# An attention and convolution kernel: weights loaded four groups deep by two engines, an earlier release of GpSimd, and another order of ScalarE's copies

**Profiler page.** The page is one execution under the profiler, slowest core; times in us unless marked ns, Lnnn a source line. Parts: engine busy times, 40 slices in busy tenths (PEclk is TensorE's granted clock), DMA queues, the critical chain, the costliest instruction groups (busy, mean ns, idle before and its releaser), DMA issues. The chain is left out here.

```text
span 12171.7 us, 324380 instructions
## 1 busy us (share of the span) xinstructions
PE 9072.4 (75%) x114746; PEld 6462.8 (53%) x114746; DVE 10502.3 (86%) x23897; ACT 10171.9 (84%) x11576; POOL 3003.3 (25%) x1648
## 2 busy tenths in 40 slices
PE   2775567777787877777878787777777777778775
PEld 2564345555555555555555555555555555555543
DVE  1000599999999999999999999999999999999997
ACT  2332389999999999999999998999999999989986
POOL 0000022222222222222222222222222222222221
PEclk9888889999999999999999999999999999989998
DMA  9667710000000000000000000000000000000003
GB/s 153 171 165 176 253 27 17 16 17 17 16 17 16 17 13 8 16 16 17 17 16 17 17 16 17 16 17 16 17 16 4 17 16 17 17 16 17 17 4 130
DMA packets 267537, 480.54 MB, mean 39 GB/s; under 512 B 196964, under 2 KB 197348, under 8 KB 248356
## 3 DMA queue, kind: packets, MB, share of 16 engines
q1 hardware_dynamic: 261348, 407.82, 14.0%
q0 software_dynamic: 4608, 51.38, 1.2%
HBM read 353.59 MB, written 105.50 MB: 38 GB/s over the span
## 5 line engine op out<-in xcount | busy, mean ns | idle before, releaser
L820 POOL TENSOR_TENSOR masked<-masked,shares_a 128x784 f32<-128x784 f32 x1600 | 2982.6, 1864 | 7532.0 <-DVE doubts L1072 5131.4
L1066 DVE MAX8 found<-scores 128x8 f32<-128x224 f32 x11200 | 3470.8, 371 | 152.2 <-ACT scores L967 119.3
L875 PE MATMUL psum<-ident_a,masked 128*128 128x128 f32 x19200 | 2717.0, 286 | 867.0 <-ACT turned_sb L994 835.4
L875 PEld LDWEIGHTS psum<-ident_a,masked 128*128 128x128 f32 x19200 | 2428.6, 198 | 1368.8 <-issue 1368.5
L994 ACT ACTIVATE turned_sb<-psum 128x512 f32<-128x512 f32 (+1 forms) x5600 | 2953.0, 570 | 208.2 <-PE psum L873 116.9
L967 ACT ACTIVATE scores<-psum 128x1568 f32<-128x1568 f32 x1600 | 2376.9, 1486 | 665.1 <-DVE minus_top L1105 633.9
L1105 DVE CUSTOM_DVE_ANT_0 masked<-masked,scores 128x3136 f32<-128x3136 f32 x800 | 2722.0, 3403 | 0.2 <-DVE scores L1097 0.2
L979 ACT ACTIVATE masked<-masked,minus_top 128x3136 f32<-128x3136 f32 x800 | 2358.9, 2949 | 0.0
L959 ACT ACTIVATE masked<-shares_a,own 128x3136 f32<-128x3136 f32 x800 | 2328.3, 2910 | 1.0
L873 PE MATMUL psum<-ident_a,masked 128*128 128x128 f32 (+1 forms) x10400 | 1752.4, 284 | 556.6 <-ACT turned_sb L994 526.7
L873 PEld LDWEIGHTS psum<-ident_a,masked 128*128 128x128 f32 (+1 forms) x10400 | 1102.0, 139 | 1304.1 <-issue 1240.2
(11 more groups left out here) (136 smaller groups left out, 6219.6 us busy)
## 6 DMA issues: line engine op xcount, KB each, us to landing
w_in<-in_L_conv_weight_dram SPq DMA_DIRECT2D x784, 144.0 KB, 2.8
points<-unit SPq DMA_DIRECT2D x128, 392.0 KB
shares_a<-share SPq DMA_DIRECT2D x32, 1568.0 KB
windows<-xg SPq DMA_DIRECT2D x42, 928.0 KB, 11.3
xg<-padded SPq DMA_DIRECT2D x32, 406.0 KB, 17.0
table<-table_sb SPq DMA_DIRECT2D x32, 404.2 KB
rows<-table SPq DMA_DIRECT2D x32, 396.0 KB
x_in<-in_x_dram POOLq DMA_DIRECT2D x8, 1568.0 KB, 12.6
```

The source lines that it names most:

```text
L820: nc.gpsimd.tensor_tensor(m, m, shares[:, t.half, k * width:(k + 1) * width], ALU.add).then_inc(logits_ready, 1)
L875: last = nc.tensor.matmul(out, block, ident[:], start=True, stop=True)
L1066: n = step(nc.vector.max(found[:, t.par, c, :], scores[:, t.par, c * PART:(c + 1) * PART]))
```

**Starting point.**

| what | value |
|---|---|
| profiled execution, its own time | 12,173.41 us |
| its span | 12,171.7 us |
| busy share of the span: TensorE, VectorE, ScalarE, GpSimd | 75%, 86%, 84%, 25% |
| stretch 304 to 608 us (`convolve`): TensorE busy, share of the DMA engines | 221.39 of 304 us, 0.66 |
| stretch 300 to 1,200 us: TensorE's transposes waiting for weights | 194.5 us in 86 waits, longest 14.2 us |
| L1096 on VectorE in `attend`, 800 times | 1,349 ns each |
| L994, a copy of a turned group on ScalarE, 5,600 times | 570 ns each |
| L967, a copy of half of the scores on ScalarE, 1,600 times | 1,486 ns each |
| stretch 4,000 to 6,000 us: the score copy (L967) waiting for VectorE (L1105) | 96.6 us in 131 waits |

**Task.**

```python
def _L0_conv_ref(x, weight, bias):          # unshared 3x3 convolution: own weights at every position
    patches = _unfold(x, K, STRIDE, PAD)     # B, 288, 3136
    patches = patches.transpose(0, 2, 1)
    out = jnp.einsum('bpi,opi->bop', patches, weight)   # weight (32, 3136, 288)
    out = out + bias[None, :, :]
    return out.reshape(B, C_OUT, OUT_H, OUT_W)

def _L1_conv_ref(x, W_emb, b_emb, W_att, b_att, W_conv, b_conv, gamma, beta):
    pts = x.reshape(b, c, n).transpose(0, 2, 1)
    p = jax.lax.stop_gradient(pts)
    p = p / jnp.maximum(jnp.linalg.norm(p, axis=1, keepdims=True), 1e-12)
    dist = _pairwise_distance(p)             # 3136 x 3136 for each image
    _, nn_idx = jax.lax.top_k(-dist, K)      # K = 16
    nbr = pts[bidx, nn_idx]
    e = pts @ W_emb + b_emb
    e_n = nbr @ W_emb + b_emb
    cat = jnp.concatenate([jnp.broadcast_to(e[:, :, None, :], e_n.shape), e_n], axis=-1)
    logits = jax.nn.leaky_relu(cat @ W_att + b_att, negative_slope=0.1)
    attn = jax.nn.softmax(logits, axis=2)
    agg = jnp.sum(nbr * attn, axis=2)
    hfeat = jnp.concatenate([pts, agg], axis=-1)
    y = hfeat @ W_conv + b_conv
    ...                                      # batch norm over all points, relu, + pts

x = x + _L0_conv_ref(_gn(x), L0_conv_weight, L0_conv_bias)      # x is (32, 32, 56, 56), fp32
x = x + _L1_conv_ref(_gn(x), ...)
```

**Modification.** There are three parts. In `convolve` the weights get four buffers instead of two; SyncE issues the loads of the first two quarters of each group and GpSimd those of the other two, each with semaphores of its own; the windows of the next row are issued in the middle of the row. In `attend` GpSimd's second piece waits for `doubt_ready` instead of `doubts_in`. And ScalarE copies turned group 0 ahead of the first half of the scores, and no longer behind it.

```diff
--- before.py
+++ after.py
@@ -136,13 +136,14 @@
 
 
     SLOTS = 4
+    DEEP = 4
     AHEAD = 2
     CHUNKS = W // (2 * SLOTS)
     KC = K * C
     with ExitStack() as stack:
         enter = stack.enter_context
         windows = enter(nc.sbuf_tensor("windows", [KC, 2, PER, BATCH * WP], FP32))
-        w_in = enter(nc.sbuf_tensor("w_in", [P, 2, SLOTS, IN_DIM], FP32))
+        w_in = enter(nc.sbuf_tensor("w_in", [P, DEEP, SLOTS, IN_DIM], FP32))
         w_turned = enter(nc.sbuf_tensor("w_turned", [KC, 4, K * P], FP32))
         conv_sb = enter(nc.sbuf_tensor("conv_sb", [P, BATCH, QN], FP32))
         ident = enter(nc.sbuf_tensor("ident_c", [P, P], FP32))
@@ -151,8 +152,8 @@
         ident_ready = enter(nc.semaphore("c_ident"))
         win0 = enter(nc.semaphore("c_win0"))
         win1 = enter(nc.semaphore("c_win1"))
-        w0 = enter(nc.semaphore("c_w0"))
-        w1 = enter(nc.semaphore("c_w1"))
+        w_loaded = [enter(nc.semaphore(f"c_w{k}")) for k in range(DEEP)]
+        w_pooled = [enter(nc.semaphore(f"c_wp{k}")) for k in range(DEEP)]
         turned = enter(nc.semaphore("c_turned"))
         wt_ready = enter(nc.semaphore("c_wt_ready"))
         multiplied = enter(nc.semaphore("c_multiplied"))
@@ -160,12 +161,14 @@
         out_stored = enter(nc.semaphore("c_out"))
         passed = enter(nc.semaphore("c_passed"))
         block = enter(nc.Block())
-        win_loaded, w_loaded = [win0, win1], [w0, w1]
+        win_loaded = [win0, win1]
         xg_rows = xg.rearrange("c h b w -> c h (b w)")
         weight_rows = weight.rearrange("o p i -> o (p i)")
 
 
-        TURN_FREE, WT_FREE, MUL_FREE, COPY_FREE = 2 * SLOTS, SLOTS, 2 * W * PER, 2
+        GROUPS_PER_LAP = 2 * W // SLOTS // DEEP
+
+        TURN_FREE, WT_FREE, MUL_FREE, COPY_FREE = DEEP * SLOTS, SLOTS, 2 * W * PER, 2
 
         def each_half(engine, body):
 
@@ -183,29 +186,43 @@
             with engine.Fori(0, QH // 2) as t:
                 for r in range(2):
                     row = t * 2 + r
-                    body(row, None, None, r, None)
+                    body(t, row, None, None, r, None)
                     for j in range(CHUNKS):
                         for u in range(2):
-                            body(row, row * W + (j * (2 * SLOTS) + u * SLOTS), j, r, u)
+                            body(t, row, row * W + (j * (2 * SLOTS) + u * SLOTS), j, r, u)
+
+        def deep(t, r, j, u):
+
+            n = (r * CHUNKS + j) * 2 + u
+            return n % DEEP, t * GROUPS_PER_LAP + (n // DEEP + 1)
+
+        def load_weights(engine, row, j, u, quarters, loaded):
+
+            first = row * W + j * (2 * SLOTS) + u * SLOTS
+            k, _ = deep(0, row % 2, j, u)
+
+            engine.wait_ge(turned, first + SLOTS)
+            for q in quarters:
+                at = (first + q * QN) * IN_DIM
+                engine.dma_start(w_in[C * q:C * (q + 1), k, :, :].rearrange("o s i -> o (s i)"),
+                                 weight_rows[:, at:at + SLOTS * IN_DIM]).then_inc(loaded[k], 16)
 
         @block.sync
         def _(sp):
-            def body(row, before, j, r, u):
-                if u is None:
-
-                    sp.wait_ge(multiplied, row * (W * PER) + W * PER)
-                    for k in range(K):
-                        sp.dma_start(windows[k:KC:K, r, :, :],
-                                     xg_rows[:, bass.ds(row + k, PER, QH), :]).then_inc(win_loaded[r], 16)
-                    return
-
-                sp.wait_ge(turned, before + SLOTS)
-                for q in range(PER):
-                    at = (row * W + j * (2 * SLOTS) + (u * SLOTS + q * QN)) * IN_DIM
-                    sp.dma_start(w_in[C * q:C * (q + 1), u, :, :].rearrange("o s i -> o (s i)"),
-                                 weight_rows[:, bass.ds(at, SLOTS * IN_DIM)]).then_inc(w_loaded[u], 16)
-
-            each_half(sp, body)
+            def load_windows(row):
+
+                sp.wait_ge(multiplied, row * (W * PER) + W * PER)
+                for k in range(K):
+                    sp.dma_start(windows[k:KC:K, row % 2, :, :],
+                                 xg_rows[:, bass.ds(row + k, PER, QH), :]).then_inc(win_loaded[row % 2], 16)
+
+            load_windows(0)
+            for row in range(QH):
+                for j in range(CHUNKS):
+                    if j == CHUNKS // 2 and row + 1 < QH:
+                        load_windows(row + 1)
+                    for u in range(2):
+                        load_weights(sp, row, j, u, (0, 1), w_loaded)
             for q in range(PER):
 
                 sp.wait_ge(copied, QN // SLOTS + COPY_FREE)
@@ -219,6 +236,10 @@
             pool.wait_ge(ident_ready, 1)
             nc.gpsimd.affine_select(out=ident[:], in_=ident[:], compare_op=ALU.not_equal, fill=1.0, base=0,
                                     pattern=[[-1, P]], channel_multiplier=1).then_inc(ident_ready, 1)
+            for row in range(QH):
+                for j in range(CHUNKS):
+                    for u in range(2):
+                        load_weights(pool, row, j, u, (2, 3), w_pooled)
 
         @block.tensor
         def _(pe):
@@ -233,18 +254,20 @@
                     last = nc.tensor.transpose(w_ps[0:KC, s, k * P:(k + 1) * P], w_in[:, u, s, k::K], ident[:])
                 last.then_inc(turned, 1)
 
-            def body(row, before, j, r, u):
+            def body(t, row, before, j, r, u):
                 if u is None:
                     gate(pe, win_loaded[r], (row - r) * (8 * K) + 16 * K, passed)
                     return
-                pe.wait_ge(w_loaded[u], (row * CHUNKS + j) * (16 * PER) + 16 * PER)
+                k_in, lap = deep(t, r, j, u)
+                pe.wait_ge(w_loaded[k_in], lap * (8 * PER))
+                pe.wait_ge(w_pooled[k_in], lap * (8 * PER))
                 for s in range(AHEAD):
-                    turn(before, s, u)
+                    turn(before, s, k_in)
 
                 pe.wait_ge(copied, (row * CHUNKS + j) * 2 + (u + 1))
                 for s in range(SLOTS):
                     if s + AHEAD < SLOTS:
-                        turn(before, s + AHEAD, u)
+                        turn(before, s + AHEAD, k_in)
 
                     pe.wait_ge(wt_ready, before + (s + 1 + WT_FREE))
                     for k in range(K):
@@ -815,7 +838,7 @@
                 width = POOL_COLS // 2
                 for k in range(2):
                     if k == 1:
-                        pool.wait_ge(doubts_in, t.count(1, 1))
+                        pool.wait_ge(doubt_ready, t.count(1, 1))
                     m = masked[:, t.ring, k * width:(k + 1) * width]
                     nc.gpsimd.tensor_tensor(m, m, shares[:, t.half, k * width:(k + 1) * width], ALU.add).then_inc(logits_ready, 1)
 
@@ -1000,11 +1023,10 @@
                     copy_turned(older, 6)
                 if tile(COPY_LAG) and tile(COPY_LAG).ends_group():
                     copy_y(tile(COPY_LAG))
-                if coming:
-                    copy_scores(coming, 0, tile(1))
                 if past:
                     copy_turned(past, 0, tile(5))
                 if coming:
+                    copy_scores(coming, 0, tile(1))
                     if coming.c == 0:
                         begin_batch(coming)
                     rise(coming, tile(RING - 1))
```

**Estimate beforehand.** The prediction took SyncE's weight issues to hold up convolve, with the DMA engines near their limit afterwards, and VectorE to pace attend. Sum: 12,180 - 180 (convolve) - 330 (attend) = 11,670 us, between 11,540 and 11,850 us.

**After the run.** New time over old: 0.9835, so faster.

The changed kernel takes 11,976.98 us, the median of 4 runs (11,973.81 to 11,981.17), against 12,176.71 us before, measured beside it: ratio 0.9835, with a 95% interval of 0.9818 to 0.9852. It is 200 us faster, where 510 us were forecast; the time lies above the range.

The account below looks back on a forecast made before the run.

Parts of the forecast that it names:

- a chance of 0.02: Whole kernel: the chance given to an unchanged time, against 0.96 for faster and 0.02 for slower.
- L1096 lasts longer the more of it lies under GpSimd's second piece, and the earlier release takes the overlap away: In attend: overlaps of 0.37 and 0.53 us give 1.21 and 1.37 us; released about 1.2 us earlier, the piece ends first.
- It then takes 0.84 us, which saves 0.51 us a tile, 408 us: In attend: L1096 falls from 1.35 to 0.84 us in each of 800 tiles, 408 us in all.
- ScalarE is then nearly as loaded as VectorE, and 0.1 us a tile is given back: In attend: ScalarE at 12.0 us a tile against VectorE's about 12.4; giving back 0.1 us a tile leaves 330 us.
- ScalarE's new order lets the score copy wait for TensorE's group 0, in exchange for copying it while VectorE still masks: In attend: this trade, with ScalarE's load, costs 0.1 us a tile; at worst VectorE's waits add 230 us.
- In `convolve` 180 of some 220 us of idle time go, as the DMA engines then come close to their limit: In convolve: buffers, mid-row windows and split issues hide most weight waits, saving 180 us; DMA engines, 0.66 busy, near their limit.
- The issue of loads: In convolve: SyncE's 0.88 us per weight issue, 3.5 us a group, about matches TensorE's time and holds up the loop.

**Why the prediction was wrong.**

The main cause of the gain is GpSimd's earlier release: with it alone the kernel took 12,016.4 us instead of 12,174.0, 158 of the 200 us, as VectorE's threshold step on the low 1,568 columns (L1096) no longer overlaps GpSimd's piece and takes 1.01 us instead of 1.35. The direction was right; the sum, 510 us, was 2.5 times too large, and the time outside the range. A difference of under 2% counts as the same, so the measured 1.65% falls where the prediction put a chance of 0.02. Step by step:

**L1096 lasts longer the more of it lies under GpSimd's second piece, and the earlier release takes the overlap away.** Right. In 800 tiles it now takes 1.005 to 1.037 us; in the tile read, the released piece ended at 6012.03 us and the instruction began at 6012.38. The Trainium skill, page "SBUF — State Buffer", section "Who interferes with whom", states that VectorE and GpSimd share one pair of ports and that this is an exclusive lock. The trace agrees: in all 785 tiles before the change in which the two overlapped, by 0.52 us in the mean, the instruction ended 0.83 to 0.85 us after GpSimd's piece.

**It then takes 0.84 us, which saves 0.51 us a tile, 408 us.** Wrong in size: 1.01 us, 0.34 us a tile, 271 us. The 0.84 us were the tail from the end of GpSimd's piece to the end of an instruction that had already begun. An instruction that starts free takes 1.01 us, so by subtraction about 0.17 us of it had passed beneath GpSimd's piece. This mis-sized term accounts for 137 us of the miss.

**ScalarE is then nearly as loaded as VectorE, and 0.1 us a tile is given back.** The term was too small, and its mechanism only in part the one named. Of the 271 us, `attend` kept 153, so 118 us were given back, 0.15 us a tile. On VectorE they are its idle time ahead of MAX8, which rose from 128 to 200 us over `attend`, and some 45 us in which a MAX8 that waits no longer starts inside the instruction before it. By the clock they divide in another way. Tiles with TensorE at its full clock (2.4 GHz) throughout took 12.51 us instead of 12.76: 0.25 of the 0.34 us, so about 70 us were lost there. The tiles touched by the half clock (1.2 GHz) took 67 us more than that, against 30 us before, another 37 us lost. The first part is not the new order's doing alone: with GpSimd's release alone, the same wait for ScalarE came at the second half of the scores (494 late tiles instead of 85), and the kernel gained 158 us. With ScalarE's 2.91 us activation cut in half, tiles at TensorE's full clock took 12.36 us instead of 12.51, so ScalarE does hold them in part.

**ScalarE's new order lets the score copy wait for TensorE's group 0, in exchange for copying it while VectorE still masks.** The trade was seen, and its price was not. At TensorE's full clock the new order alone is better: a tile takes 12.68 us instead of 12.76. But with it alone TensorE ran at the half clock for 1,736 us of `attend` (1,043 before), the tiles that this touched cost 204 us instead of 30, and the kernel became 113 us slower. In the spell that was read, the score copy came late because it stood behind group 0. With some of TensorE's groups turned twice, so that it idled less, the same order was 76 us faster than before. The clock was left out of the prediction, although the profile showed it at 0.95 in that stage. Beside the earlier release the order costs next to nothing, since the two effects cancel: tiles at the full clock fell from 12.57 to 12.51 us, some 40 us, and the touched ones cost 67 us instead of 20. The release and the change of `convolve`, each alone, gained 158 and 48 us, together 206, and the whole change 200. The Trainium skill, page "TensorE: Matmul & The Clock Gate", section "What's actually happening", states that the clock is set by how busy TensorE has been recently. The two runs with added work agree: the time at the half clock fell from 1,736 to 424 us and from 608 to 331 us.

**In `convolve` 180 of some 220 us of idle time go, as the DMA engines then come close to their limit.** Wrong: 43 us went in the traces, and with this part alone the kernel gained 48 us. The wait for weights did vanish, as said (194.5 us between 300 and 1,200 us before, none after). But the DMA engines were no limit: their share was 0.66 and 0.62 from 304 to 912 us before and 0.65 after. Two losses were missing from the sum. TensorE's program there is written out, and its instructions come in 16 KB blocks; these were 8.2 and 8.6 us apart during a window transfer and 4.4 us in the median, and TensorE's 40 stops of over 1 us between 300 and 1,100 us each ended 2.3 to 3.5 us after a block began. So its idle time fell by 73 us only, from 231 to 159. And the half clock, which before had fallen mostly on idle time, now fell on work (154 of 201 us, against 63 of 198), and the same matmuls took 727 us instead of 698. With the windows cut to a thirty-second from the third row on, `convolve` took 774 us instead of 886: TensorE was idle for 83 us less, and its matmuls took 28 us less, at the half clock for 68 instead of 201 us. So it is shown that the long stops hang on the window transfers; that late blocks are the link rests on the times at which they begin. The issue of loads, which the prediction named as a limit, was none: with all loads issued by SyncE `convolve` took 890 us, and SyncE waited for TensorE in half of the time.

So the forecast of 510 us ends at 200 by three terms: 137 us from the tail taken for the whole instruction, 137 us in `convolve` (180 forecast, 43 found), and about 40 us more handed back in `attend` (118 instead of 78).

What stays open: what sets off each fall of TensorE's clock, and so why it was lower with ScalarE's new order and with less work on ScalarE; one fall was read, after 1.81 us without work. Which part of the change of `convolve`, the buffers or the earlier windows, brought its 43 us was not run either.

**What to carry to other kernels.**

When an instruction overlaps a blocker, the time from the blocker's end to its own end is the price of its tail, not of the instruction; look for one that ran free, or count its start as well (0.84 us against 1.01 here). Before moving a wait from the pace-setting engine to TensorE, look at TensorE's granted clock: an order that is better at the full clock can lose where the clock falls, and a little repeated work in TensorE's gaps can pay (50 us here). When one late transfer is removed, ask what else was late behind it, such as the instruction blocks of a written-out program, and whether the idle time that goes had been hiding a slow clock.

**What the runs showed of the hardware.**

In all 785 tiles in which VectorE's tensor_scalar of 128x1568 (L1096) began under a GpSimd tensor_tensor, it ended 0.83 to 0.85 us after it; begun free it takes 1.01 us. Stops of TensorE in written-out code ended 2.3 to 3.5 us after the start of a 16 KB instruction block, and blocks came up to 9.3 us apart while the windows were read, against 4.4 us in the median. Halving ScalarE's 2.91 us activation more than doubled the time at which TensorE ran at the half clock, 1,564 us against 608, and left `attend` within 13 us. Adding work to TensorE, 1,717 us busy instead of 1,566 in a stretch of 2,000 us, made the kernel some 50 us faster.
